# A decoder block on eight cores: some row moves issued by GpSimd, a load on another queue, two filler runs fewer, and new orders on every engine

### What does this kernel compute?

```python
x = x + linear_attention(layernorm(x), w_qkv, w_out, decay)      # 16 heads, decaying scan over the tokens
x = x + cross(layernorm(x), ctx, w_in, b_in, w_out, b_out, w_ct, b_ct)
x = x + ffn(layernorm(x), w_up, w_down)

def linear_attention(x):
    q, k, v = split(x @ w_qkv); q = elu(q) + 1; k = elu(k) + 1
    kv, ks = decay_scan(k * v), decay_scan(k)                    # s_t = sigmoid(decay) * s_(t-1) + x_t
    return (q * kv / clip(sum(q * ks))) @ w_out

def cross(mask, enc):                # attends over the 256 features, 8 heads of 8, band |i - j| <= 64
    q, k, v = split(mask.T @ w_in.T + b_in)
    o = softmax(banded(q @ k.T / sqrt(8))) @ v
    return einsum(relu((o @ w_out.T + b_out).T) * enc, w_ct) + b_ct

def ffn(h):                          # Walsh-Hadamard transform, 8-bit activations, ternary weights
    h = square(relu(hbitlinear(h, w_up)))
    return hbitlinear(h, w_down)
```

### Which lines change?

Of the ten row moves of each of the pairs 1, 2 and 3, the four that carry k's rows alone (the second list of `SINGLE_SLOTS`) are issued by GpSimd, on a semaphore of their own, and the other six stay with SyncE. Pair 0 keeps all ten on SyncE. The load of x for pair 1 goes first on ScalarE's queue, ahead of the weights there, instead of second on SyncE's. The third and fourth filler run (four matmuls each) are gone. All five orders are new; the computation is the same. In them the linear attention of all four pairs stands ahead of the first `max` unit.

```diff
--- before.py
+++ after.py
-WARM = 9, 4, 4, 4
+WARM = 9, 4
     "SP": """
-        load_x.0 load_x.1 load_x.2 load_x.3 load_wlin.0 load_ffn.0 load_tables.0 load_cross.0 load_gates.0
-        load_slots.0 rows1.0 rows2.0 rows3.0 rows1.1 rows3.1 rows2.1 rows2.2 rows_m.0 rows1.2 rows3.2 rows_m.1
-        rows1.3 rows2.3 rows3.3 rows_m.2 rows_m.3 store_y.0 store_y.1 store_y.2 store_y.3""",
+        load_x.0 load_x.2 load_x.3 load_wlin.0 load_tables.0 load_cross.0 load_ffn.0 load_gates.0 load_slots.0
+        rows1.0 rows3.0 rows2.0 rows2.1 rows1.1 rows3.1 rows1.2 rows2.2 rows3.2 rows_m.0 rows1.3 rows3.3 rows2.3
+        rows_m.1 rows_m.2 rows_m.3 store_y.0 store_y.1 store_y.2 store_y.3""",
     "PE": """
-        warm.0@0 warm.1@1 xn1_t.0@0 lin_qk.0@1 xn1_t.1@0 lin_v.0@2 lin_qk.1@0 xn1_t.2@1 den.0@2 lin_v.1@3
-        den_t.0@2 lin_v.2@1 lin_out.0@0 lin_qk.2@3 den.1@0 xn1_t.3@2 qk.0@4 lin_qk.3@2 den.2@3 w_mean.0@0
-        less1.0 den_t.1@1 den_t.2@3 lin_out.1@1 less2.0 mix_bias.0@0 lin_out.2@3 lin_v.3@1 v.0@3 qk.1@4
-        max.0.0@2 max.0.1@0 max.0.2@6 less1.1 less2.1 max.0.3@2 max.0.4@0 qk.2@4 den.3@6 warm.2@7 less1.2 v.1@7
-        less2.2 den_t.3@6 m_t.0@7 max.1.0@4 max.1.1@6 max.1.2@0 up_w.0@2 lin_out.3@3 prob.0.0@4 max.1.3@6
-        prob.0.1@0 prob.0.2@2 prob.0.3@4 max.1.4@6 pv.0.0@0 pv.0.1@0 prob.0.4@2 max.2.0@6 qk.3@4 m_t.1@1
-        pv.0.2@0 pv.0.3@0 pv.0.4@0 less1.3 max.2.1@6 max.2.2@0 less2.3 v.2@2 v.3@3 max.2.3@4 max.2.4@6
-        prob.1.0@0 att2.0@3 prob.1.1@4 prob.1.2@0 prob.1.3@6 pv.1.0@2 pv.1.1@2 m_t.2@3 max.3.0@0 max.3.1@4
-        prob.1.4@6 pv.1.2@2 max.3.2@0 max.3.3@6 pv.1.3@2 pv.1.4@2 prob.2.0@4 prob.2.1@0 max.3.4@2 att2.1@6
-        prob.2.2@4 prob.2.3@0 prob.2.4@2 att2_t.0@7 att2_t.1@6 m_t.3@4 pv.2.0@5 pv.2.1@5 pv.2.2@5 mix.0@4
-        mix.1@0 prob.3.0@2 prob.3.1@6 prob.3.2@0 pv.2.3@5 pv.2.4@5 pv.3.0@4 prob.3.3@2 prob.3.4@6 pv.3.1@4
-        pv.3.2@4 pv.3.3@4 pv.3.4@4 att2.2@5 ct.0@4 ct.1@6 att2.3@7 x2_t.0@6 x2_t.1@4 att2_t.2@5 att2_t.3@7
-        had1.0@6 mix.2@7 mix.3@4 had1.1@5 ct.2@4 q1_t.0@6 ct.3@7 x2_t.2@4 q1_t.1@5 x2_t.3@7 up.0@6 up.1@5
-        had1.2@7 had1.3@6 q1_t.2@7 q1_t.3@6 up.2@7 up.3@6 had2.0@5 had2.1@7 down_w.0@6 warm.3@4 q2_t.0@5
-        had2.2@4 had2.3@5 q2_t.1@7 down.0@6 q2_t.2@4 down.1@6 q2_t.3@5 down.2@4 down.3@5""",
+        warm.0@0 warm.1@1 xn1_t.0@0 xn1_t.1@1 lin_qk.0@2 lin_v.0@3 lin_qk.1@1 lin_v.1@0 xn1_t.2@3 den.0@2
+        lin_qk.2@4 den.1@5 den_t.0@2 xn1_t.3@3 lin_v.2@5 den_t.1@3 lin_out.0@2 lin_qk.3@4 lin_v.3@5 qk.0@0
+        den.2@3 less1.0 lin_out.1@5 den.3@4 den_t.2@3 less2.0 v.0@2 den_t.3@4 lin_out.2@3 lin_out.3@2 qk.1@4
+        v.1@3 w_mean.0@2 less1.1 max.0.0@0 max.0.1@6 less2.1 qk.2@2 max.0.2@0 qk.3@4 max.0.3@6 less1.2 max.0.4@0
+        less1.3 less2.2 less2.3 max.1.0@0 max.1.1@2 m_t.0@6 v.2@7 max.1.2@0 v.3@6 max.1.3@2 max.1.4@4 max.2.0@6
+        prob.0.0@0 prob.0.1@2 prob.0.2@0 max.2.1@4 pv.0.0@2 pv.0.1@2 prob.0.3@0 max.2.2@6 m_t.1@3 max.2.3@4
+        max.2.4@0 mix_bias.0@3 prob.0.4@6 pv.0.2@2 pv.0.3@2 prob.1.0@6 max.3.0@0 max.3.1@4 m_t.2@3 pv.0.4@2
+        prob.1.1@6 max.3.2@0 max.3.3@2 max.3.4@4 pv.1.0@6 pv.1.1@6 prob.1.2@0 prob.1.3@2 att2.0@7 prob.1.4@4
+        prob.2.0@0 pv.1.2@6 pv.1.3@6 m_t.3@7 prob.2.1@4 prob.2.2@2 prob.2.3@0 pv.1.4@6 pv.2.0@7 pv.2.1@7
+        pv.2.2@7 prob.2.4@2 prob.3.0@0 prob.3.1@4 att2.1@6 att2_t.0@2 pv.2.3@7 pv.2.4@7 prob.3.2@2 prob.3.3@0
+        prob.3.4@4 pv.3.0@6 pv.3.1@6 mix.0@2 att2_t.1@3 pv.3.2@6 pv.3.3@6 pv.3.4@6 mix.1@2 att2.2@3 att2.3@6
+        up_w.0@2 ct.0@7 ct.1@3 att2_t.2@4 att2_t.3@5 x2_t.0@7 x2_t.1@3 mix.2@4 had1.0@7 mix.3@3 had1.1@6
+        down_w.0@3 ct.2@4 ct.3@2 q1_t.0@7 x2_t.2@6 q1_t.1@4 x2_t.3@2 up.0@7 up.1@4 had1.2@6 had1.3@7 q1_t.2@6
+        q1_t.3@7 up.2@6 up.3@7 had2.0@2 had2.1@6 q2_t.0@2 had2.2@7 q2_t.1@6 had2.3@2 q2_t.2@7 down.0@6 down.1@3
+        q2_t.3@2 down.2@7 down.3@2""",
     "ACT": """
-        load_lin_qk.0 zero_v.0 load_lin.0 zero_v.1 zero_v.2 exp_decay.0 zero_v.3 copy_xn1_t.0 exp_lin.0
-        copy_xn1_t.1 copy_xn1_t.2 exp_lin.1 sum_weights.0 sum_weights.1 exp_lin.2 copy_xn1_t.3 part1.0 exp_lin.3
-        part2.0 part3.0 raise_weights.0 raise_weights.1 spread_v.0 part1.1 part2.1 part3.1 part1.2
-        round_weights.0 part2.2 spread_v.1 part3.2 keep_m.0 keep_up.0 exp.0.0 exp.0.1 exp.0.2 exp.0.3 exp.0.4
-        keep_m.1 part1.3 copy_att2.0 part2.3 part3.3 spread_v.2 spread_v.3 exp.1.0 exp.1.1 exp.1.2 exp.1.3
-        keep_m.2 exp.1.4 copy_att2.1 exp.2.0 exp.2.1 exp.2.2 copy_att2_t.0 copy_att2_t.1 keep_m.3 exp.2.3
-        exp.2.4 relu_mix.0 relu_mix.1 exp.3.0 exp.3.1 exp.3.2 exp.3.3 exp.3.4 copy_att2.2 copy_att2.3
-        round_weights.1 copy_x2_t.0 copy_att2_t.2 copy_att2_t.3 copy_x2_t.1 relu_mix.2 relu_mix.3 round1.0
+        load_x.1 load_lin_qk.0 load_lin.0 zero_v.0 zero_v.1 zero_v.2 zero_v.3 exp_decay.0 copy_xn1_t.0
+        copy_xn1_t.1 exp_lin.0 exp_lin.1 copy_xn1_t.2 copy_xn1_t.3 exp_lin.2 exp_lin.3 sum_weights.0 part1.0
+        sum_weights.1 part2.0 part3.0 spread_v.0 part1.1 part2.1 spread_v.1 part3.1 raise_weights.0 part1.2
+        part1.3 part2.2 part2.3 part3.2 keep_m.0 part3.3 spread_v.2 spread_v.3 round_weights.0 exp.0.0 exp.0.1
+        exp.0.2 exp.0.3 keep_m.1 exp.0.4 exp.1.0 keep_m.2 copy_att2.0 exp.1.1 raise_weights.1 round_weights.1
+        exp.1.2 exp.1.3 exp.1.4 exp.2.0 keep_m.3 exp.2.1 exp.2.2 exp.2.3 copy_att2.1 exp.2.4 exp.3.0
+        copy_att2_t.0 exp.3.1 exp.3.2 exp.3.3 exp.3.4 copy_att2_t.1 relu_mix.0 copy_att2.2 copy_att2.3
+        relu_mix.1 copy_att2_t.2 copy_x2_t.0 copy_x2_t.1 copy_att2_t.3 relu_mix.2 relu_mix.3 keep_up.0 round1.0
         round1.1 lower_q1.0 lower_q1.1 copy_x2_t.2 copy_x2_t.3 relu_up.0 relu_up.1 square.0 square.1 round1.2
-        round1.3 lower_q1.2 lower_q1.3 relu_up.2 square.2 relu_up.3 square.3 round2.0 keep_down.0 lower_q2.0
-        round2.1 round2.2 lower_q2.1 round2.3 lower_q2.2 lower_q2.3""",
+        round1.3 lower_q1.2 lower_q1.3 relu_up.2 square.2 relu_up.3 square.3 round2.0 round2.1 lower_q2.0
+        keep_down.0 round2.2 lower_q2.1 round2.3 lower_q2.2 lower_q2.3""",
     "DVE": """
-        zero_warm.0 set_consts.0 stats1.0 set_ident_b.0 norm1.0 set_decay.0 stats1.1 stats1.2 norm1.1 stats1.3
-        norm1.2 phi.0 times_v.0 scan.0 invert.0 phi.1 divide.0 times_v.1 scan.1 residual1.0 stats2.0 norm1.3
-        norm2.0 phi.2 times_v.2 set_band.0 scan.2 set_v_ones.0 invert.1 invert.2 divide.1 phi.3 divide.2
-        scale_weights.0 residual1.1 stats2.1 residual1.2 stats2.2 norm2.1 times_v.3 scan.3 set_mix_bias.0
-        norm2.2 max.0.0 max.0.1 max.0.2 max.0.3 max.0.4 combine_max.0 invert.3 parts_m.0 clip_weights.0 divide.3
-        max.1.0 max.1.1 max.1.2 residual1.3 max.1.3 stats2.3 max.1.4 norm2.3 combine_max.1 parts_m.1 max.2.0
-        max.2.1 max.2.2 max.2.3 max.2.4 divide2.0 combine_max.2 parts_m.2 max.3.0 max.3.1 max.3.2 max.3.3
-        max.3.4 combine_max.3 divide2.1 parts_m.3 residual2.0 residual2.1 divide2.2 divide2.3 stats3.0 stats3.1
-        floors.0 floors.1 scales1.0 scales1.1 residual2.2 residual2.3 stats3.2 clip_weights.1 stats3.3 floors.2
+        zero_warm.0 set_consts.0 stats1.0 stats1.1 set_decay.0 norm1.0 norm1.1 stats1.2 stats1.3 set_ident_b.0
+        set_v_ones.0 norm1.2 norm1.3 phi.0 times_v.0 scan.0 phi.1 times_v.1 scan.1 invert.0 invert.1 divide.0
+        phi.2 residual1.0 stats2.0 times_v.2 scan.2 norm2.0 divide.1 phi.3 times_v.3 scan.3 invert.2 residual1.1
+        invert.3 divide.2 stats2.1 divide.3 set_band.0 norm2.1 residual1.2 residual1.3 stats2.2 stats2.3
+        scale_weights.0 norm2.2 norm2.3 max.0.0 max.0.1 max.0.2 max.0.3 max.0.4 combine_max.0 parts_m.0 max.1.0
+        max.1.1 max.1.2 max.1.3 max.1.4 max.2.0 combine_max.1 parts_m.1 max.2.1 max.2.2 max.2.3 max.2.4
+        combine_max.2 set_mix_bias.0 parts_m.2 max.3.0 max.3.1 max.3.2 max.3.3 max.3.4 combine_max.3 parts_m.3
+        divide2.0 divide2.1 clip_weights.0 clip_weights.1 divide2.2 divide2.3 residual2.0 residual2.1 stats3.0
+        stats3.1 floors.0 floors.1 scales1.0 scales1.1 residual2.2 residual2.3 stats3.2 stats3.3 floors.2
         floors.3 scales1.2 scales1.3 differences1.0 differences1.1 differences2.0 differences2.1 differences1.2
-        scales2.0 scales2.1 differences1.3 differences2.2 differences2.3 scales2.2 scales2.3 output.0 output.1
+        scales2.0 scales2.1 differences2.2 differences1.3 differences2.3 scales2.2 scales2.3 output.0 output.1
         output.2 output.3""",
     "POOL": """
-        root1.0 spread_decay.0 root1.1 root1.2 root1.3 times_q_ks.0 times_q_kv.0 times_q_kv.1 times_q_ks.1
-        root2.0 times_q_ks.2 times_q_kv.2 root2.1 root2.2 times_q_ks.3 times_q_kv.3 root2.3 apply_gate.0
-        apply_gate.1 root3.0 root3.1 apply_gate.2 apply_gate.3 root3.2 root3.3 sums1.0 sums1.1 sums2.0 sums2.1
-        sums1.2 sums2.2 sums1.3 sums2.3""",
+        root1.0 root1.1 root1.2 root1.3 spread_decay.0 times_q_ks.0 times_q_kv.0 times_q_ks.1 times_q_kv.1
```

(37 more changed lines are left out.)

### What did one profiled run look like?

One profiled execution on the slowest core, in us unless ns is written; L12 is line 12 of the kernel. 1 busy time (PEld: TensorE's weight loads), 2 busy tenths in 40 slices (PEclk: granted clock), 3 DMA queues, 4 the chain that ended last, 5 costly groups with the idle time before them and its releaser, 6 DMA issues.

```text
span 111.8 us, 3757 instructions; the slowest of 8 cores (109.4 to 111.8 us)
## 1 busy us (share of the span) xinstructions
PE 93.1 (83%) x1525; PEld 69.2 (62%) x1525; DVE 77.7 (69%) x228; ACT 70.4 (63%) x112; POOL 22.7 (20%) x38
## 2 busy tenths in 40 slices
PE   5975979988976968999999679789987988597870
PEld 2344969777853537867686557568665766495750
DVE  2327949789999998599499396700019998988841
ACT  5942182343874671597798537798983669689560
POOL 0034251522142000010000000005000826675000
PEclk9999999999999996799999999999999999999998
DMA  2998999733413351410143100000000000000022
GB/s 39 196 287 196 359 287 216 157 83 93 117 29 86 102 151 56 133 56 3 52 117 98 46 4 6 6 9 6 6 0 3 0 0 0 0 6 0 0 90 97
DMA packets 7783, 8.92 MB, mean 80 GB/s; under 512 B 952, under 2 KB 6680, under 8 KB 7704
## 3 DMA queue, kind: packets, MB, share of 16 engines
q1 hardware_dynamic: 7224, 7.91, 26.0%
q10 hardware_dynamic: 544, 0.79, 3.1%
HBM read 4.92 MB, written 0.52 MB: 49 GB/s over the span
## 4 chain that ended last, share of the span: by engine, by line
DVE 33%; PE 30%; DMA 11%; ACT 9%; issue 8%; SPq 7%; POOL 1%; DVEq 0%; ACTq 0%
PE banks L514 25%; DMA x_rest<-in_x 7%; DVE blk_max L1203 6%; SPq L478 4%; PE banks L518 4%; ACT probs L844 3%; DVE top L1306 2%; DVE sums L1157 2%; DVE stats L1106 2%; DMA qk_mov<-m_kept 2%; DVE lin L1136 2%; DMA qk_mov<-qk_parts 2%; ACT m_kept L844 2%; DVE xn L1116 2%; DVE top L1271 1%
## 5 line engine op out<-in xcount | busy, mean ns | idle before, releaser
L1203 DVE TENSOR_REDUCE blk_max<-banks 128x16 f32<-128x1024 f32 x20 | 23.5, 1217 | 5.4 <-PE banks L514 5.3
L844 ACT ACTIVATE probs<-banks 128x1024 f32<-128x1024 f32 x20 | 19.4, 1025 | 3.4 <-PE banks L514 3.1
L514 PE MATMUL banks<-qk_mov 64*64 64x192 bf16 (+1 forms) x512 | 16.6, 238 | 3.3 <-DMA qk_mov<-qk_parts 0.8
L514 PEld LDWEIGHTS banks<-qk_mov 64*64 64x64 bf16 x512 | 10.1, 108 | 8.2 <-issue 3.0
L514 PE MATMUL banks<-band,ident_b 64*64 64x192 bf16 (+2 forms) x288 | 13.4, 240 | 0.0
L514 PE MATMUL banks<-xn_t,wqkv 128*128 128x128 f32 x96 | 12.2, 276 | 0.3 <-DMA wqkv<-in_w_qkv 0.3
L844 ACT ACTIVATE qk_parts<-banks,first 128x512 bf16<-128x512 f32 x12 | 8.2, 684 | 6.7 <-PE banks L514 6.6
L514 PEld LDWEIGHTS banks<-xn_t,wqkv 128*128 128x128 f32 x96 | 11.7, 192 | 1.0 <-DMA wqkv<-in_w_qkv 0.7
L514 PE MATMUL banks<-probs,v_aug 128*32 128x192 f32 (+1 forms) x256 | 11.6, 304 | 0.4 <-ACT probs L844 0.3
L1349 POOL TENSOR_TENSOR rstd<-var_eps,minus_half 128x1 f32<-128x1 f32 x8 | 4.8, 596 | 27.7 <-DVE var_eps L1111 27.7
L514 PEld LDWEIGHTS banks<-probs,v_aug 128*32 128x32 f32 x256 | 8.2, 109 | 2.5 <-ACT probs L844 0.9
(11 more groups left out here) (133 smaller groups left out, 180.0 us busy)
## 6 DMA issues: line engine op xcount, KB each, us to landing
qk_mov<-qk_parts SPq DMA_DIRECT2D x32, 64.0 KB, 2.0
qk_mov<-in_slots SPq DMA_DIRECT2D x2, 512.0 KB, 13.8
qk_mov<-qk_parts SPq DMA_DIRECT2D x8, 128.0 KB, 2.4
wqkv<-in_w_qkv ACTq DMA_DIRECT2D x1, 512.0 KB, 6.7
w_raw<-in_w_up SPq DMA_DIRECT2D x1, 512.0 KB, 9.4
w_raw<-in_w_down SPq DMA_DIRECT2D x1, 512.0 KB, 9.2
gate<-in_ctx SPq DMA_DIRECT2D x1, 512.0 KB, 13.6
out<-y_out SPq DMA_DIRECT2D x4, 128.0 KB, 1.7
```

Source lines behind the costliest of these rows:

```text
L514: return nc.tensor.matmul(out, lhsT=lhsT, rhs=rhs, start=start, stop=stop, skip_group_check=not check)
L844: return nc.scalar.activation(out, in_, func, **kw)
L1203: v.tensor_reduce(out, pair_of("max", p, j)[:].rearrange("p r (w t) -> p r w t", t=BLK), AX.X, ALU.max).then_inc(unit_max_done, 1)
```

### How long did it take before?

| what | value |
| --- | --- |
| median of 3 runs | 114.74 us (114.61 to 115.46) |
| the profiled execution's own time | 113.92 us |
| its span on the slowest core (core 5) | 111.8 us |
| spans of the 8 cores | 109.4 to 111.8 us |
| busy: TensorE, VectorE, ScalarE, GpSimd | 93.1, 77.7, 70.4, 22.7 us |
| granted clock, mean of core 5 | 0.981 |

### Did it help?

The edit saved 2.9% of the run time.

The changed kernel takes 111.54 us (median; 111.40 to 114.83) beside 114.67 us for the kernel before (113.75 to 115.46). The ratio is 0.9708 with a 95% interval of 0.9655 to 0.9761: 2.9% faster. Ratios compare only executions in the chip's usual state; in the one of 114.83 us two cores of one die had a granted clock of 0.83. A second set of runs on another chip gave 0.9727 (0.9654 to 0.9800). The profiled execution took 111.63 us, its slowest core (core 6) spanned 109.8 us, and the cores 108.0 to 109.8 us.

The account below looks back on a forecast made before the run. The prediction took VectorE's maxima, feeding ScalarE's exponentials, as the bound. Of at most 4.5 us idle time removed it passed on 2.5 us: 114.7 less 2.5 is 112.2 us, range 109.5 to 116.0 us.

Parts of the forecast that it names:

- the start: Beginning of the kernel, ahead of the maxima stretch: taken as unchanged by the change.
- The maxima: VectorE's reductions: idle time before those of pairs 2 and 3, 4.5 us, goes; their end comes at most 4.5 us earlier.
- What is passed on: From the end of the reductions onward: 2.5 us of the 4.5 us gained there reaches the total time.
- ScalarE as the limit: Behind the reductions: pair 0's exponentials start later, more remain for the end, and ScalarE, busy 10.29 of 12 us, limits.
- the FFN behind it: Last part of the kernel, behind the exponentials: taken as unchanged.
- the two filler runs: TensorE's third and fourth filler runs, removed by the change: said to lie off the path, with no effect on time.
- The other side: Pair 1's maxima wait some 3 us for GpSimd's slower, late issues; about 116.5 us; slower by over 1% given 0.23.

### Why was the prediction right in its total and wrong in its terms?

The forecast was 112.2 us; the kernel takes 111.54 us beside 114.67 us before, ratio 0.9708 (0.9655 to 0.9761). That the total came out is in part luck: the start was slower than assumed, less of the gain in the maxima was passed on, and a shorter FFN (the last part) made up for some of it.

**The main cause** of the measured gain is that GpSimd issues four of the ten row moves of pairs 1 to 3. Each such issue holds SyncE's queue for about 0.6 us, ten in a row for more than 6 us, and now and then one takes 1.5 us; TensorE stood waiting for the last of them, 1.8 and 2.0 us in the median of eight cores on two chips. With GpSimd's moves alone put into the kernel before, these waits are gone, the maxima end 1.0 to 1.2 us earlier in the median of the cores and the ratio is 0.9811 (0.9742 to 0.9880), and 0.9705 (0.9594 to 0.9816) in an earlier, smaller set. With GpSimd's moves taken out of the changed kernel the waits are 5.1 us and the ratio is 1.0131 (0.9988 to 1.0274): the new orders by themselves bring nothing that was measured. The whole change, on the chip where GpSimd's moves alone gave 0.9811, gave 0.9727 (0.9654 to 0.9800). About two thirds of the gain is thus GpSimd's by this set (1.9 of 2.7%), and what the orders add on top, about 1 us, is not clear of the scatter. The orders are worth more than that beside GpSimd's moves, but a slower start, told below, takes much of it back: with the start mended the ratio is 0.9464 (0.9378 to 0.9551), beside 0.9705 for GpSimd's moves alone in the same set.

**The maxima.** The prediction said that the idle time ahead of VectorE's reductions of pairs 2 and 3, 4.5 us, would go, and that the reductions would end up to 4.5 us earlier. In the median of the cores the idle time ahead of all twenty reductions fell from 5.6 to 1.7 us and the end of the maxima moved from 69.0 to 64.8 us. This step held, in kind and size, although they start 3.7 us later. (The rest of the shorter stretch is VectorE's linear attention work of pairs 2 and 3, which now stands ahead of it.) It credited the orders more than the moves: the packing exists only while GpSimd helps, since without it the maxima end at 70.1 us.

**What is passed on, and why.** The step that failed reads "I pass on 2.5 us of the 4.5, and take the FFN behind it and the start as unchanged", with ScalarE as the limit from the end of the maxima to the last exponential. All three parts were off in the median over the cores:

- The last exponential ends 1.5 us earlier, not 2.5. The limit is TensorE: from 66 to 79 us it is busy for 12.68 us of 13 on the slowest core, ScalarE for 11.90, and the chain that ended last holds one exponential of 1.03 us in this stretch and is otherwise TensorE's. Extra ScalarE work of 3.9 us there moved the last exponential by 2.1 us; extra TensorE work of 5.7 us moved it by 6.1 us, though TensorE then also paused for 1.3 to 2.5 us for no reason that the profile shows, so that the size of this answer is not exact. The second residual then starts only 0.3 us earlier: VectorE's new order does the divisions of pairs 2 and 3 ahead of the residuals of pairs 0 and 1, which the chain shows as 1.5 us between the last products of pairs 2 and 3 and the residual. No run put them back.
- The start is not unchanged. VectorE's first phi moved from 11.0 to 13.3 us, because it now sets the decay before it normalizes, and the decay waits for ScalarE's four zero fills; TensorE waited 1.90 us on the slowest core for the normalized x, and on five of the eight cores its granted clock then fell from 2.4 to 1.2 GHz for part of the first projections (0.79 of full speed on average from 8 to 16 us). Those five have their first phi at 13.3 to 13.8 us, the three others at 12.2 us, so that the lower clock is over 1 us of the delay. With the normalization moved ahead of the decay the clock reads 1.00, phi comes at 11.4 us and the kernel takes 109.81 us, ratio 0.9464 (0.9378 to 0.9551): the start was worth 2.4 points, or 1.7 us by the medians of the times.
- The FFN is shorter. From the start of the second residual to that of the last output it takes 23.9 us instead of 25.7 in the median core. The timelines give a reason that no run tried: pairs 2 and 3, whose divisions are already done, follow pairs 0 and 1 after 5.2 instead of 6.7 us.

By the medians of each point the parts add up: start +2.3 us, from there to the first maximum +1.4, maxima -7.9, from their end to the second residual +3.9, from there to the end -1.6, in all -1.9 us, as the span (110.6 to 108.7). The slowest core's span fell by as much in these two profiled executions, 2.0 us (111.8 to 109.8). The 3.1 us by the medians of the times are more mainly because the profiled execution of the kernel before, with 113.92 us, was 0.8 us quicker than its median. On the other chip the slowest core's span fell by 3.6 us (113.0 to 109.4) and the median's by 2.1; its late cores had lost less at the start (latest first phi 13.1 before, 13.8 after) than the median had (11.0 to 13.5). How much that counts in general was not tried.

**The fillers and the x load.** The prediction called the two filler runs (TensorE matmuls on zeros) off the path. With both of them and the old place of the x load back, the kernel took 113.68 us beside 116.11, and the difference to the changed kernel stands ahead of the first maximum, where only the x load acts. So the fillers are off the path, as said, as far as one run of both together can tell; the x load, of which the prediction said nothing, is worth about 1 us.

**The other side.** The feared way to a slower kernel was that GpSimd's issues take longer than SyncE's and start too late for pair 1. They take 0.52 us each against about 0.6 us, and they land 2.4 us after their issue, as SyncE's do in the same trace. The Trainium skill (DMA: Bandwidth & Descriptors, SWDGE vs HWDGE vs iDMA) calls the hardware path behind SyncE the faster one to set up; this trace does not show that for these 64 KB moves. They did stand behind GpSimd's last root of the second norm, which ended at 36.49 us, and pair 1's were issued from 36.77 us, in time for its maxima at 43.99 us.

The remedy itself is one that the Trainium skill names (Perfetto Trace Analysis, DMA Optimizations): where issuing and not moving is the bottleneck, spreading the DMAs over the engines that can issue them may help. The runs agree: in the kernel before, the DMA engines' busy share was 0.33 in the stretch from 54 to 63 us, while SyncE's queue issued nearly without a gap up to 61 us.

### What carries over to other kernels?

A queue of many small DMAs is an engine of its own: add up its issues between the moment when their data are ready and the moment when the last one is needed, and if TensorE waits for that last one, split the issuing before reordering anything. When one gap is closed, ask which engine limits the next stretch: busy shares of 0.98 and 0.92 do not tell how much of an extra microsecond is passed on, the chain that ended last and a run with added work do, if one also looks at what pauses the added work brings. Where eight cores set the time, compare medians and extremes over all of them, and more than one execution. Look at the start too: here a wait put there by a new order was paid nearly in full and hid inside a win.

### What did the runs show of the hardware?

- A plain 64 KB move inside SBUF, issued by GpSimd, held that engine for 0.52 us (6.2 us for twelve) and landed in 2.4 us, no slower than SyncE's with 0.60 us and 2.4 us in the same trace. In the kernel before, where SyncE issued them all, they landed in 2.0 us.
- Single issues on SyncE took up to 2.35 us (changed kernel with all moves back on SyncE) where their like took 0.58 us. What such an issue waits for, the trace does not show.
- TensorE's granted clock fell to 1.2 GHz for a while early in the first projections of the changed kernel on five of the eight cores, after idle times of 1.83 to 2.52 us. On the slowest core 24 matmuls of 128 columns took 4.50 us and the next 24 took 2.84 us. On the other three cores it stayed at 2.4 GHz, after idle times of 1.42, 1.50 and 2.69 us, and the first 24 took 2.92 to 3.00 us: the length of the idle time alone did not decide it.
- The kernel before, timed against itself, gave 1.0014 (0.9960 to 1.0069), while a set of three rounds on another chip put its own median at 116.11 us, 1.3% above the 114.67 us of the main set.
